# Mixture-of-experts down projection in row groups: 176 rows as 128 and 48, with the rests of two blocks in two 64-row tiles

## The diff under test

The 176 rows of a block's down projection are split as 128 and 48. The 128 rows are one matmul over the full array. The 48-row rest of an even block stands on partitions 0 to 47, that of an odd block on partitions 64 to 111, so the two belong to different 64-row tiles of the array. TensorE does the down projections of two neighbouring blocks together, in every second iteration: both full matmuls, then both rests. The last block, number 78, is alone. The rests of an odd block's weights are needed on partitions 64 to 111; VectorE copies them there, once per pair, from the expert's weights. The second transpose of an odd block takes 112 columns so that the 48 land on rows 64 to 111. ScalarE's copies out of PSUM and GpSimd's scatters also go in pairs, one iteration later than before.

```diff
-FD = FE // 2
+FL = FE - P
...
+    odd_down = sb("odd_down", [P, D])
...
+    def paired(n):
+
+        if n < 0 or n >= NBLK or (n % 2 == 0 and n < NBLK - 1):
+            return ()
+        return (n - 1, n) if n % 2 else (n,)
+
+    def rest_rows(n):
+        return slice(64 * (n % 2), 64 * (n % 2) + FL)
...
-                sp.dma_start(wx[0:FD, first:first + n, 4 * FE:4 * FE + D], io["w_down"][first:first + n, 0:FD, :].rearrange("e p n -> p e n")).then_inc(w_in, 16)
-                sp.dma_start(wx[0:FD, first:first + n, 4 * FE + D:WXW], io["w_down"][first:first + n, FD:FE, :].rearrange("e p n -> p e n")).then_inc(w_in, 16)
+                sp.dma_start(wx[:, first:first + n, 4 * FE:4 * FE + D], io["w_down"][first:first + n, 0:P, :].rearrange("e p n -> p e n")).then_inc(w_in, 16)
+                sp.dma_start(wx[0:FL, first:first + n, 4 * FE + D:WXW], io["w_down"][first:first + n, P:FE, :].rearrange("e p n -> p e n")).then_inc(w_in, 16)
...
-            for i in range(NBLK + 3):
+            for i in range(NBLK + 4):
                 n = i + AHEAD_G
                 if n < NBLK:
                     gather(n)
-                n = i - 3
-                if 0 <= n:
+                for n in paired(i - 4):
                     pool.wait_ge(y_out, n + 1)
                     nc.gpsimd.indirect_dma_start(out=slot_rows[:, :], ...
...
-                n = i - 3
-                if 0 <= n:
+                for n in paired(i - 4):
                     act.wait_ge(y_done, n + 1)
                     if n >= RING:
                         act.wait_ge(y_sent[n % RING], 16 * (n // RING))
...
-                    nc.vector.tensor_copy(hT[0:FD, n % 2, :], s2[0:FD, n % 2, 1, 0:D]).then_inc(ht_out, 1)
+                    nc.vector.tensor_copy(hT[:, n % 2, :], s2[:, n % 2, 1, 0:D]).then_inc(ht_out, 1)
+                    if n % 2 == 0 and n + 1 < NBLK:
+                        if n == 0:
+                            dve.wait_ge(w_in, 16 * 18)
+                        need(dve, y_done, n)
+                        e = nc.vector.value_load(expert_i[0:1, n + 1:n + 2], min_val=0, max_val=NE - 1)
+                        nc.vector.tensor_copy(odd_down[64:64 + FL, :], wx[0:FL, bass.ds(e, 1), 4 * FE + D:WXW].rearrange("p a n -> p (a n)")).then_inc(odd_out, 1)
...
-                    for k in range(2):
-                        last = nc.tensor.transpose(s2[0:FD, n % 2, 1, P * k:P * k + P], hb[:, n % 2, FD * k:FD * k + FD], ident[:])
-                    last.then_inc(ht_done, 1)
-                n = i - 3
-                if 0 <= n:
-                    pe.wait_ge(ht_out, n + 1)
-                    need(pe, y_out, n - 1)
-                    e = block_weights(n)
-                    for k in range(2):
-                        col = 4 * FE + D * k
-                        last = nc.tensor.matmul(last2[:, n % 2, 0:D], hT[0:FD, n % 2, P * k:P * k + P], wx[0:FD, bass.ds(e, 1), col:col + D].rearrange("p a n -> p (a n)"),
-                                                start=(k == 0), stop=(k == 1))
-                    last.then_inc(y_done, 1)
+                    nc.tensor.transpose(s2[:, n % 2, 1, 0:P], hb[:, n % 2, 0:P], ident[:])
+                    first = P - 64 * (n % 2)
+                    nc.tensor.transpose(s2[0:FE - first, n % 2, 1, P:D], hb[:, n % 2, first:FE], ident[:]).then_inc(ht_done, 1)
+                pair = paired(i - 3)
+                if pair:
+                    pe.wait_ge(ht_out, pair[-1] + 1)
+                    need(pe, odd_out, len(range(1, pair[-1] + 1, 2)))
+                    need(pe, y_out, pair[0])
+                    e = {n: block_weights(n) for n in pair}
+                    for n in pair:
+                        nc.tensor.matmul(last2[:, n % 2, 0:D], hT[:, n % 2, 0:P], wx[:, bass.ds(e[n], 1), 4 * FE:4 * FE + D].rearrange("p a n -> p (a n)"),
+                                         start=True, stop=False)
+                    for n in pair:
+                        rows = rest_rows(n)
+                        rest_down = odd_down[rows, :] if n % 2 else wx[rows, bass.ds(e[n], 1), 4 * FE + D:WXW].rearrange("p a n -> p (a n)")
+                        nc.tensor.matmul(last2[:, n % 2, 0:D], hT[rows, n % 2, P:D], rest_down, start=False, stop=True).then_inc(y_done, 1)
```

More of the change, by code:

```diff
@@ L1077, in mixture @@
     y_used, x_final = sem("y_used"), sem("x_final")
+    odd_out = sem("e_odd_out")
     def packed(u):
```

## What the kernel has to compute

```python
def ffn(h, router_w, w_gate, w_up, w_down, sh_gate, sh_up, sh_down, sh_gate_w):
    h = h.reshape(-1, 256)                              # 2048 tokens
    probs = softmax(h @ router_w.T)                     # 16 experts
    top_vals, top_idx = top_k(probs, 4)
    top_vals = top_vals / maximum(top_vals.sum(-1, keepdims=True), 1e-9)
    comb = zeros((2048, 16)).at[arange(2048)[:, None], top_idx].add(top_vals)
    g = einsum('nh,ehi->eni', h, w_gate)                # i = 176
    u = einsum('nh,ehi->eni', h, w_up)
    y = einsum('eni,eih->enh', silu(g) * u, w_down)     # w_down (16, 176, 256)
    routed = einsum('enh,ne->nh', y, comb)
    shared = silu(h @ sh_gate) * (h @ sh_up) @ sh_down  # 704 wide
    return routed + sigmoid(h @ sh_gate_w) * shared
```

## Baseline

| | |
|---|---|
| time, median of 3 (lowest to highest) | 737.57 us (737.32 to 743.67) |
| span of the profiled execution, first to last instruction | 734.9 us |
| busy over the span: TensorE, VectorE, ScalarE, GpSimd | 91%, 51%, 39%, 45% |
| routed stage, first gather to last scatter | 472.0 to 679.2 us |
| of it 545 to 565 us: TensorE, VectorE, ScalarE, GpSimd busy | 20.00, 5.42, 7.71, 15.43 us |
| granted TensorE clock there | 1.00 |
| routed product on VectorE (L1405), mean of one | 342 ns |
| gather (L1166), issue to landing, median | 2.8 us |
| scatter (L1193), issue to landing, median | 2.4 us |

### Profiler output for the unedited kernel

How to read it: one execution, slowest core, us unless ns; L and a number is a source line. 1 busy time by engine, 2 the same in 40 slices (tenths; PEclk the granted TensorE clock), 3 DMA queues, 4 the chain that set the end, 5 groups by cost and what they waited for, 6 DMA issues and landing times. The chain is left out here.

```text
span 734.9 us, 18365 instructions
## 1 busy us (share of the span) xinstructions
PE 671.1 (91%) x6839; PEld 514.6 (70%) x6839; DVE 377.3 (51%) x814; ACT 287.4 (39%) x646; POOL 327.7 (45%) x421
## 2 busy tenths in 40 slices
PE   4799999877899999999975899799999999999997
PEld 4667776545778787878752588567777777777885
DVE  3545663436356565656517899643222222222678
ACT  1445556431234444444443622133333343333321
POOL 2348744433211212221003532477777777776332
PEclk9979999979689999999997999989999999999998
DMA  7000000001111111111106891033333333332871
GB/s 210 15 10 13 11 10 12 16 8 29 21 29 32 31 31 31 30 34 25 18 4 204 216 240 46 19 103 100 104 101 101 107 103 101 108 101 87 287 251 43
DMA packets 49556, 55.85 MB, mean 76 GB/s; under 512 B 8462, under 2 KB 43776, under 8 KB 49472
## 3 DMA queue, kind: packets, MB, share of 16 engines
q1 hardware_dynamic: 39124, 33.16, 16.9%
q0 software_dynamic: 7584, 20.72, 8.8%
q10 hardware_dynamic: 2764, 0.80, 0.5%
HBM read 34.34 MB, written 14.55 MB: 67 GB/s over the span
## 5 line engine op out<-in xcount | busy, mean ns | idle before, releaser
L1552 PE MATMUL s<-wx,routed_out 128*128 x316 | 108.4, 466 | 0.3 <-issue 0.3
L1405 DVE TENSOR_TENSOR routed_out<-s,routed_out 128x176 f32<-128x176 f32 x79 | 27.0, 342 | 141.7 <-ACT routed_out L1252 141.5
L736 ACT ACTIVATE b_pt<-s 128x1024 f32<-128x1024 f32 x64 | 63.5, 1020 | 77.8 <-PE s L788 77.8
L1193 POOL DMA_INDIRECT slot_rows<-stage,dest x79 | 78.0, 987 | 28.3 <-issue 19.2
L1166 POOL DMA_INDIRECT routed_in<-normed_rows,token x79 | 78.1, 988 | 26.3 <-issue 20.7
L1571 PE MATMUL last<-wx,routed_out 88*128 x316 | 81.5, 380 | 0.7 <-DVE routed_out L1410 0.6
L718 DVE TENSOR_REDUCE b_mx<-s 128x8 f32<-128x1024 f32 x32 | 39.2, 1225 | 71.8 <-PE s L833 71.8
L1552 PEld LDWEIGHTS s<-wx,routed_out 128*128 128x128 f32 x316 | 54.4, 192 | 18.1 <-issue 1.4
L1174 POOL TENSOR_TENSOR h_full<-h_full,silu_gate 128x512 f32<-128x512 f32 (+1 forms) x24 | 34.8, 1450 | 68.1 <-ACT h_full L1233 68.1
L1571 PEld LDWEIGHTS last<-wx,routed_out 88*128 88x128 f32 x316 | 53.6, 190 | 5.8 <-issue 1.5
L680 POOL TENSOR_TENSOR b_rot<-b_by_cos,b_by_sin 128x256 f32<-128x256 f32 x16 | 12.4, 773 | 94.5 <-DVE b_by_cos L705 86.9
(11 more groups left out here) (271 smaller groups left out, 1390.3 us busy)
## 6 DMA issues: line engine op xcount, KB each, us to landing
wx<-slot_rows SPq DMA_DIRECT2D x16, 512.0 KB, 8.8
b_qk<-b_rot SPq DMA_DIRECT2D x128, 32.0 KB
wx<-in_w_gate SPq DMA_DIRECT2D x4, 528.0 KB
wx<-in_w_up SPq DMA_DIRECT2D x4, 528.0 KB
wx<-in_w_down SPq DMA_DIRECT2D x4, 528.0 KB
x_sb<-in_x SPq DMA_DIRECT2D x4, 512.0 KB, 6.5
normed_rows<-stage SPq DMA_DIRECT2D x4, 512.0 KB, 3.9
out<-x_sb SPq DMA_DIRECT2D x16, 128.0 KB, 3.4
```

The lines of the kernel that those rows point to most:

```text
L736: nc.scalar.activation(pt[:, c % 2, u].rearrange("p h q -> p (h q)"), s2[:, u].rearrange("p a n -> p (a n)"), ACT.Exp, scale=HD_B ** -0.5) ...
L1193: nc.gpsimd.indirect_dma_start(out=slot_rows[:, :], out_offset=bass.IndirectOffsetOnAxis(ap=dest[:, n:n + 1].bitcast(U32), axis=0), in_=ys ...
L1552: last = nc.tensor.matmul(s2[:, n % 2, 0, 0:2 * FE], xT[:, n % 2, P * k:P * k + P], wx[:, bass.ds(e, 1), 2 * FE * k:2 * FE * k + 2 * FE].r ...
```

## Measured

The kernel now needs 6.2% more time.

The changed kernel takes 787.83 us (median of 4, 781.47 to 794.18), the kernel before in the same comparison 740.62 us: 1.062 times, with a 95% interval of 1.054 to 1.070. The ratio leaves out each kernel's slowest run, which lies more than 1.5% above its fastest. The forecast was 734.3 us. Single runs of the kernel before lie between 737 and 754 us over all comparisons, so the traces carry the argument: spans of 779.7 us after and 734.9 us before.

What follows compares the result with a forecast made beforehand. GpSimd's gather and scatter issues were taken as the bound: TensorE at most 4.8 us early, less about 0.5 for the drain, leaves 4.3 us, so 733.3; 1 us for held-up issues gives 734.3 us, range 731.5 to 738.5.

Steps and rivals of the forecast that it cites:

- TensorE then needs 2.28 us per block: Routed stage: with paired rests overlapping, TensorE needs 2.28 us per block, 17 us less over 39 pairs.
- What the overlap gains: Down projection's four rest passes per pair: 0.43 us if two row groups really overlap, 0.86 us if not.
- hope from the attention: Attention's 8-row matmuls on four row groups take 0.039 us each, a full pass 0.11, so overlap was expected.
- GpSimd as the limit: Routed stage: GpSimd's 158 issues stay 1.285 us apart, so TensorE can be at most 4.8 us early at the last block.
- The drain behind it: Last blocks' products, copies and single rest: they give back about 0.5 us of the gain.
- the last scatter 2.4 us sooner: End of routed stage: last scatter about 2.4 us sooner, so VectorE's first half behind it isn't in the way.
- way to the other side: VectorE's rest copies stop GpSimd's issues, 13 us in all: 746 us at worst, about 740 if half; slower by over 1%: 0.07.

## Looking back

### Why the prediction was wrong

The forecast was 734.3 us, a little faster. The kernel took 787.8 us, 1.062 times the kernel before.

**The main cause: register loads in TensorE's sequencer.** The pair's down projection needs the numbers of two experts, and the kernel loads both behind TensorE's wait for VectorE's copy of the transposed product. In the trace the first load starts at 551.5, when the copy has ended (551.41), each takes 0.65 us from start to start, and the full matmuls start behind the second, at 552.87. The array runs out of work 0.63 us behind the copy (552.04) and starts again 0.83 us later. The chain that closes a pair is, by the timelines of the changed kernel: full passes 0.86, rests and both changes of the array 0.83, token transposes 0.28, gate and up 1.19, Silu, product and copy 1.21 (550.20 to 551.41), the loads and what follows them up to the full matmuls 1.46; in sum 5.83 us, which is the pair. With the two loads taken out of this place alone (their registers kept from gate and up), a pair took 4.89 us instead of 5.85 and the kernel 741.1 us, beside 747.3 for the kernel before; with one of them left, 5.16 us, where the chain less one load gives 5.18; with both put ahead of the wait for the copy, 5.61 us. The routed stage went from 240.6 us back to 201.0, where the kernel before has 201.8.

**Why the same number of loads was free before.** The changed kernel has as many loads per block as the kernel before, two. There the load of the down projection ran while the array was still busy with the gate and up matmuls: its records (L1533) start at 550.6 to 551.2, those matmuls run from 550.67 on, and the down projection starts at 552.08. But the sequencer had little to spare: a third load per block made a block 3.06 us instead of 2.49 and cost 42 us, so by this estimate it was at work for about 2.41 of every 2.49 us. The pairs put the two loads, 1.30 us, back to back behind a copy that ends 0.63 us before the array runs out of work (551.41 against 552.04).

**The step that failed first: "TensorE then needs 2.28 us per block".** It summed the array's passes from a trace in which the array was 100% busy, and took the sequencer to follow at any pace, and the change between full array and 64-row tiles to cost nothing. It needs 2.93 us (5.855 / 2): per pair the forecast had 4.98 less 0.43, and the kernel takes 4.98 less 0.43 for the overlap, plus 0.35 for the change of the array, plus 0.95 for the loads.

**What the overlap gains was mis-sized too.** The forecast had 0.43 us per pair for two rests side by side. The overlap is real: with both rests in one tile, and the loads away, a pair took 0.44 us longer (5.33 against 4.89). But going from the full array to 64-row tiles and back costs 0.35 us each time: the split into 128 and 48 alone, with nothing paired, made a block 2.84 us instead of 2.49 and the kernel 1.026 times as long, with 0.30 us around the rests (1.16 against 0.86) and 0.05 at the transposes behind them (0.27 against 0.22). What is left of the overlap's gain is 0.09 us per pair (4.89 against 4.98), 3.5 us over 39 pairs, where the forecast had 17 before it set GpSimd's limit against it. The forecast took its hope from the attention, whose 8-row matmuls take 0.039 us each; that couldn't show the price of a change, as 32 of them stand in a row there.

**GpSimd as the limit.** The forecast capped the gain by GpSimd, which issued a gather or scatter every 1.285 us. In the changed kernel this limit isn't reached: GpSimd waits about 1 us per pair for ScalarE's copies. With the pair's loads taken out it is busy back to back again, 5.15 us per pair, and its last gather starts at 664.46 us (forecast 662.7) and lands about 2.8 us on, at 667.3; TensorE takes that block up at 668.3, so at 4.89 us per pair it is just slow enough not to wait. The drain behind it takes 9.8 us instead of 7.6: the last pair's transposes wait 0.56 us for VectorE's product and the single block 0.92 us for ScalarE's copy, where the forecast had allowed 0.5 us in all. From GpSimd's first gather to its last scatter it is 206.2 us, 1.0 less than the 207.2 before; the forecast had the last scatter 2.4 us sooner. So even with the loads away the stage gains only 0.8 us. The 0.991 times of the kernel without the loads isn't explained by that and stays open; the granted clock differs from run to run (0.923 to 0.958 in ten runs of that kernel).

**The forecast's way to the other side was another one.** It was that VectorE's 39 copies of rests would hold up GpSimd. They didn't: over the whole run a scatter took 991 ns on average and a gather 986, where they had taken 987 and 988.

### To carry to other kernels

Ahead of a change that regroups work with run-time addresses, add up the sequencer's own instructions for one round of the loop as you add up the passes: here a sequencer that was busy for about 2.41 of 2.49 us left no gap of the array in the page. Keep a register that was loaded once (0.96 us per pair here), or load it ahead of the waits that come late (0.24). Row tiling of a small remainder has to earn back the change of the array: here one round trip cost 0.35 us and one overlap gave 0.43, so that several overlaps between two changes would be needed for a gain worth having; no run shows that case.
